# Fused adaLN block: group 0's maxima sent before a copy, query steps among the score blocks, output product and first feed-forward steps in halves

## Chip, cores and metric

The kernel runs on the 8 cores of one Trainium2 chip, each with its own share of the tokens and no exchange between them. The metric is the device time in microseconds (us) of the slowest core. The kernel before took 791.42 us as the median of 3 runs (791.35, 791.42 and 793.52). The engines are TensorE (PE; PEld are its weight loads), VectorE (DVE), ScalarE (ACT), GpSimd (POOL) and SyncE (SP), which issues most transfers.

## The reference

```
mod = (silu(c) @ wmod) -> sa, ca, ga, sb, cb, gb          # ga, gb: magnitude at least 0.25
h = layernorm(x) * (1 + ca) + sa                          # x: 2048 x 1024
q, k, v = h @ Wq, h @ Wk, h @ Wv                          # 32 query heads, 8 key groups, 32 wide
q, k = rope(q), rope(k)
x = x + ga * (softmax(causal(q k^T / sqrt(32))) v) @ Wo
h = layernorm(x) * (1 + cb) + sb
g = h @ Wg + h @ g_lora_a @ g_lora_b                      # Wg, Wu, Wd: 4-bit codes times absmax
u = h @ Wu + h @ u_lora_a @ u_lora_b                      # 2752 wide, LoRA rank 16
y = relu(g) * u
out = x + gb * (y @ Wd + y @ d_lora_a @ d_lora_b)
```

## The kernel before

Each core owns 256 tokens in two halves of 128 (one low, one high tile of the sequence) and computes keys and values for all the tokens that they may see. All matmuls on activations are float32 or float32r. The order on each engine is written out by hand as one instruction stream per engine; the streams meet only at semaphores, and each engine carries out its own in order. The stages, with times of the profiled core:

- Up to about 189 us: modulation sums, layer norm, keys and values of 8 blocks, and the queries. The queries of the 256 own tokens are made in four "uses" of two 128-wide tiles; one use is 16 steps of `query_step` (two tiles by 8 contractions). The last, `EARLY_USES + 2`, makes the tiles of groups 6 and 7.
- 189 to 206: the score blocks of group 0. `score_block(0, j)` for nine `j` (pairs of a "high" and a "var" block for four heads, then one for the diagonals) writes one of two PSUM buffers, from which VectorE takes row maxima (`row_max`, which counts up `s_used`). `turn_max(0)` turns the negated maxima, VectorE copies them to `mrow` (`copy_max`), and ScalarE's queue sends them into `qs` as an additional row (`store_max`).
- 206 to 217: the last query use, its copy to SBUF on ScalarE (`copy_kq`), then the attention loop begins. Its first `scores` needs the row of maxima (`row_in`) and that copy (`raw_ready`).
- 217 to 457: 8 groups of 17 steps: `scores`, exp on ScalarE, `values`, with the next group's score blocks between. ScalarE and VectorE decode the 4-bit weights beside it: a unit is a 128 x 1024 piece of one weight; six Prelu passes on ScalarE (`line`), three operations on VectorE (`decode`). 33 of the 66 units are written to DRAM (`stash`).
- 459 to 508: output product into `y_ps[t]` (t is the token half, two column halves each), gate and residual (`y_t`, `x1`), layer norm, turning (`wide_ps`), modulation on ScalarE (`modulate_own`, into `h2`), and the LoRA product `z`. ScalarE has five units to decode around it.
- 508 to 765: 22 feed-forward steps: `gate_and_up(i)` into `gu_ps[i % 3]` (32 passes of 256 columns in the profile, and the LoRA part), relu on ScalarE, the product of relu and up on VectorE (`x3`, counted by `x3_done`), and two steps later `down(i - 2)`. Steps 1, 3, 5, ... use weights decoded meanwhile, the others stashed ones. ScalarE's stream after the copy of `z` is three units of decoding, the relu of step 0, two more units, the relu of step 1, and so on.
- The end: gate row of `gb`, the last down products, output.

The semaphore `o_done` counts finished parts of the output product; it also frees the space in which `d_ring` lies, for SyncE's loads and VectorE's decoding. In the profile one float32 matmul shows as two passes.

## Time and profile before

| | before |
|---|---|
| median of 3 runs | 791.42 us |
| the profiled execution | 792.39 us |
| its span, slowest core (core 2) | 790.2 us |
| spans of the 8 cores | 783.0 to 790.2 us |
| TensorE busy | 729.0 us, 92% |
| ScalarE busy | 570.1 us, 72% |
| VectorE busy | 516.7 us, 65% |
| mean granted TensorE clock, core 2 | 0.968 |

The profile is of one execution. Its own time (792.39) is the span from first to last instruction and 2.2 us around it. Matmuls are pipelined, so a start-to-start distance is read as a pass's cost, not the duration of one. A granted clock of 1.00 is 2.4 GHz, 0.50 is 1.2 GHz. "Idle before" names what ended the wait.

### The profile page before, as it was taken

The numbers are of one execution on the slowest core, as the hardware profiler recorded it, in microseconds if no ns is written. First come the engines' busy times: TensorE is split into PE (matmuls) and PEld (weight loads), VectorE is DVE, ScalarE is ACT, GpSimd is POOL, SyncE is SP. The second block draws the span as 40 slices with busy tenths as digits, with TensorE's granted clock in tenths as the row PEclk, the third lists the DMA queues.
The fourth block names the chain that finished last, engine by engine and source line by source line (L and its number), as shares of the span: only waits on it lengthen the run. The fifth ranks groups of instructions, "written<-read, shape, count | busy, mean of one in ns | idle before, by whom it ended". The sixth has DMA issues, their size and how long they took to land.

```text
span 790.2 us, 8184 instructions; the slowest of 8 cores (783.0 to 790.2 us)
## 1 busy us (share of the span) xinstructions
PE 729.0 (92%) x2750; PEld 460.8 (58%) x2750; DVE 516.7 (65%) x820; ACT 570.1 (72%) x690; POOL 41.8 (5%) x80
## 2 busy tenths in 40 slices
PE   0559999998799999999999997699999999999997
PEld 0448888886663453554544433477676676676652
DVE  6678889766396999998998658344453736464002
ACT  1116877746089989889889699499999999995000
POOL 0001100001001011020221000000000000000000
PEclk9999999998699999999999999699999999999995
DMA  8897988559177697888956855735766665381001
GB/s 256 280 312 225 300 263 270 176 138 262 53 210 208 203 274 184 271 235 234 297 167 235 277 175 182 206 102 161 239 203 188 190 196 148 112 250 35 0 1 53
DMA packets 68970, 153.58 MB, mean 194 GB/s; under 512 B 8256, under 2 KB 37024, under 8 KB 67904
## 3 DMA queue, kind: packets, MB, share of 16 engines
q1 hardware_dynamic: 60576, 123.25, 52.9%
q0 software_dynamic: 6864, 24.53, 9.5%
q10 hardware_dynamic: 1488, 5.28, 2.0%
q8 instruction: 22, 0.36, 0.2%
q14 instruction: 20, 0.16, 0.1%
HBM read 126.52 MB, written 26.48 MB: 194 GB/s over the span
## 4 chain that ended last, share of the span: by engine, by line
PE 81%; ACT 6%; DVE 6%; DMA 5%; issue 1%; DVEq 0%; ACTq 0%
PE ps L1359 20%; PE ps L1280 15%; PE ps L1373 11%; PE ps L1168 6%; PE ps L1182 6%; ACT dec_sb L649 5%; PE ps L1258 4%; PE ps L1229 4%; PE ps L1261 3%; PE ps L1363 3%; DMA wm_sb<-wmod_d 3%; PE ps L1223 2%; PE ps L1121 1%; PE ps L1134 1%; DVE wm_sb L870 1%
## 5 line engine op out<-in xcount | busy, mean ns | idle before, releaser
L649 ACT ACTIVATE dec_sb<-dec_sb,cuts_sb 128x1024 f32<-128x1024 f32 (+1 forms) x330 | 372.0, 1135 | 5.6
L1359 PE MATMUL ps<-h_sb,gu_ring_sb 128*128 128x256 f32 (+1 forms) x704 | 157.4, 382 | 0.0
L1359 PEld LDWEIGHTS ps<-h_sb,gu_ring_sb 128*128 128x128 f32 (+1 forms) x704 | 130.6, 188 | 20.3 <-issue 1.9
L765 ACT ACTIVATE pt_sb<-ps 128x512 f32<-128x512 f32 x136 | 81.3, 598 | 30.0 <-PE ps L1258 22.6
L1373 PE MATMUL ps<-d_ring_sb,x_sb 128*128 128x512 f32 (+1 forms) x176 | 89.9, 638 | 0.0
L1280 PE MATMUL ps<-pt_sb,v_fix_sb 128*64 128x512 f32 x160 | 85.4, 617 | 0.0
L1094 DVE SCALAR_TENSOR_TENSOR x_sb<-relu_sb,ps 128x256 f32<-128x256 f32 (+1 forms) x22 | 9.2, 420 | 111.7 <-ACT relu_sb L808 111.7
L832 DVE SCALAR_TENSOR_TENSOR dec_sb<-cod_sb,dec_sb 128x1024 f32<-128x1024 f32 (+1 forms) x66 | 80.6, 1220 | 1.5
L829 DVE TENSOR_SCALAR cod_sb<-cod_sb 128x1024 f32<-128x1024 int32 (+1 forms) x66 | 44.9, 680 | 47.0 <-ACT dec_sb L649 47.0
L649 ACT ACTIVATE dec_sb<-cod_sb,cuts_sb 128x1024 f32<-128x1024 int32 (+1 forms) x66 | 74.1, 1127 | 0.0
L870 DVE CUSTOM_DVE_ANT_0 wm_sb<-wm_sb,silu_c_sb 128x1024 f32<-128x1024 f32 x48 | 57.6, 1222 | 11.5 <-DMA wm_sb<-wmod_d 11.3
L1280 PE MATMUL ps<-pt_sb,v_var_sb 128*128 128x512 f32 x112 | 57.7, 595 | 0.0
L1373 PEld LDWEIGHTS ps<-d_ring_sb,x_sb 128*128 128x128 f32 (+1 forms) x176 | 31.0, 196 | 40.5 <-issue 40.5
L1168 PE MATMUL ps<-h_sb,wkv_sb 128*128 128x256 f32 x224 | 54.0, 380 | 0.0
L981 DVE TENSOR_REDUCE cand_sb<-ps 128x1 f32<-128x1024 f32 x32 | 39.0, 1219 | 20.9 <-PE ps L1223 20.8
L1182 PE MATMUL ps<-wkv_sb,h_sb 128*128 128x256 f32 x224 | 52.7, 380 | 0.0
L1258 PE MATMUL ps<-qs_sb,ks_sb 97*128 97x512 f32 x112 | 50.5, 532 | 0.2 <-ACT pt_sb L765 0.2
L1261 PE MATMUL ps<-qs_sb,ks_sb 97*128 97x512 f32 x80 | 44.9, 561 | 2.6 <-DMA ks_sb<-kones_d 2.5
L672 ACT ACTIVATE h_sb<-ps,mod_c_sb 128x256 f32<-128x256 f32 x56 | 31.4, 562 | 20.9 <-PE ps L1121 20.8
L1261 PEld LDWEIGHTS ps<-qs_sb,ks_sb 97*128 97x128 f32 x80 | 15.0, 187 | 53.4 <-issue 37.5
L1182 PEld LDWEIGHTS ps<-wkv_sb,h_sb 128*128 128x128 f32 x224 | 41.1, 191 | 4.7
L1121 PE MATMUL ps<-ident_sb,xn_sb 128*128 128x128 f32 x96 | 18.9, 281 | 26.6 <-DVE xn_sb L885 25.7
(138 smaller groups left out, 892.4 us busy)
## 6 DMA issues: line engine op xcount, KB each, us to landing
stash<-dec_sb SPq DMA_DIRECT2D x33, 512.0 KB, 4.9
wm_sb<-wmod_d POOLq DMA_DIRECT2D x32, 512.0 KB, 6.1
scl_sb<-dscale_d SPq DMA_DIRECT2D x44, 256.0 KB
gu_ring_sb<-stash SPq DMA_DIRECT2D x22, 512.0 KB, 5.7
cod_sb<-gcodes_d SPq DMA_DIRECT2D x21, 512.0 KB, 5.6
cod_sb<-ucodes_d SPq DMA_DIRECT2D x21, 512.0 KB, 5.4
cod_sb<-dcodes_d SPq DMA_DIRECT2D x21, 512.0 KB, 6.4
wm_sb<-wmod_d SPq DMA_DIRECT2D x16, 512.0 KB, 7.8
```

Of the source, the lines that this page charges most:

```text
L649: ins = act.activation(dec[b][0:rows, 0:cols], source[0:rows, 0:cols], ACT.Prelu, scale=scale, bias=cuts[0:rows, i:i + 1], alpha=alpha)
L765: act.activation(pt[at % PT_RING][:], st_ps[at % 2], ACT.Exp, scale=SCALE).then_inc(p_ready, 1)
L829: dve.tensor_scalar(clamped, code, LEAST, MOST, ALU.max, ALU.min).then_inc(clamp_done, 1)
L832: STT(chained, clamped, CHAIN_ZERO, chained, ALU.add, ALU.subtract).then_inc(t_done, 1)
L870: dve.tensor_tensor_reduce(w[:], w[:], silu_c[:], 1.0, 0.0, ALU.mult, ALU.add, mod_c[:, m, t:t + 1]).then_inc(mod_done, 1)
L1168: last = pe.matmul(kq_ps[use][:, part * OWN:(part + 1) * OWN], wkv[:, k, part * P:(part + 1) * P], h_of[b][:, k, :], start=(k == 0), stop= ...
L1182: last = pe.matmul(v_ps[b][:, t * DKV:(t + 1) * DKV], h_of[b][:, k, t * P:(t + 1) * P], wkv[:, k, DKV:2 * DKV], start=(k == 0), stop=(k == ...
L1258: last = pe.matmul(st_ps[at % 2], ks[b][:, first:first + P], q[t], start=(t == 0), stop=(t == 1))
L1261: last = pe.matmul(st_ps[at % 2], ks[b][:, j * P:(j + 1) * P], q[kind == "high"], start=True, stop=not diagonal)
L1280: pe.matmul(to, w, pt[at % PT_RING][:], start=(s < 2), stop=(s == NS - 1), skip_group_check=True).then_inc(p_used, 1)
L1359: last = pe.matmul(out, w[:, k * n:(k + 1) * n], h2[:, k, :], start=(k == 0 and u == G), stop=False, skip_group_check=True)
L1373: return pe.matmul(y_ps[t][:, half, :], x3[i % 3][0:n, t * P:(t + 1) * P], d_ring[i % D_RING][0:n, half * HALF:(half + 1) * HALF], start=( ...
```

## The change

There are three edits.

1. On ScalarE `store_max(0)` is issued ahead of `copy_kq(EARLY_USES + 2)`. On TensorE the first eight steps of the last query use stand one behind each of the first eight score blocks, the other eight stay behind `turn_max(0)`.
2. `o_done` is counted after each column half of the output product, and VectorE does gate, residual and statistics by column halves. The waits elsewhere count to 4 instead of 2.
3. Gate-and-up of steps 0 and 1 is made by token halves (`own_half`): step 0's first half behind the turning of the first token half, step 1's first half behind that of the second; then `z`; then the second halves, each with its LoRA part (`gate_lora`).

```
--- before.py
+++ after.py
@@ -546,7 +546,7 @@
                         load_unit(n)
                         sent = n + 1
                 load_step(2, (G, U))
-                sp.wait_ge(o_done, 2)
+                sp.wait_ge(o_done, 4)
                 for i in range(RING - 1):
                     load_step(i, (DN,))
                 for i in range(NF):
@@ -742,7 +742,6 @@
                 copy_kq(EARLY_USES)
                 lines([NBLK - 1])
                 copy_kq(EARLY_USES + 1)
-                copy_kq(EARLY_USES + 2)
 
                 def store_max(g):
 
@@ -751,6 +750,7 @@
                                   mrow[:].bitcast(F32)).then_inc(row_in[g % GROUP_BUFS], DMA)
 
                 store_max(0)
+                copy_kq(EARLY_USES + 2)
                 for g in range(NKV):
                     units = ahead(units_of_group, g)
                     if g == NKV - 1:
@@ -836,7 +836,7 @@
                         elif u == DN:
                             to = d_ring[step % D_RING]
 
-                            dve.wait_ge(o_done, 2)
+                            dve.wait_ge(o_done, 4)
                             if step >= D_RING:
                                 dve.wait_ge(d_used, step - D_RING + 1)
                         else:
@@ -1068,13 +1068,17 @@
                     decoded(range(units_before_x1[t], units_before_x1[t + 1]))
 
                     one = slice(t, t + 1)
-                    dve.wait_ge(o_done, t + 1)
                     dve.wait_ge(gates_copied, 1)
-                    chain.link(dve.tensor_tensor(y_t[t][:], y_ps[t].rearrange("p a n -> p (a n)"), ga_bc, ALU.mult))
-                    dve.wait_ge(xres_in, 2 * DMA)
-                    dve.tensor_tensor(x1[t][:], y_t[t][:], x1[t][:], ALU.add).then_inc(x1_ready, 1)
-                    dve.wait_ge(x1_ready, t + 1)
-                    chain.link(moments(dve, chain, x1[t][:], stats[:, t, :, :], mv[:, t, :]))
+                    for half in range(2):
+                        cols = slice(half * HALF, (half + 1) * HALF)
+                        dve.wait_ge(o_done, 2 * t + half + 1)
+                        chain.link(dve.tensor_tensor(y_t[t][:, cols], y_ps[t][:, half, :], ga_bc[:, cols], ALU.mult))
+                        dve.wait_ge(xres_in, 2 * DMA)
+                        dve.tensor_tensor(x1[t][:, cols], y_t[t][:, cols], x1[t][:, cols], ALU.add).then_inc(x1_ready, 1)
+                        dve.wait_ge(x1_ready, 2 * t + half + 1)
+                        last = dve.bn_stats(stats[:, t, half, :], x1[t][:, cols])
+                    chain.link(last)
+                    chain.link(dve.bn_aggr(mv[:, t, :], stats[:, t, :, :]))
                     dve.tensor_scalar(work[:, 0, one], mv[:, t, 1:2], EPS, None, ALU.add).then_inc(var_ready, 1)
                     dve.wait_ge(sqrt_done, NBLK + t + 1)
                     inverse_root(dve, chain, work[:, :, one])
@@ -1288,8 +1292,10 @@
 
                 for j in range(NMAX):
                     score_block(0, j)
+                    if j < KD:
+                        query_step(EARLY_USES + 2, j)
                 turn_max(0)
-                for step in range(2 * KD):
+                for step in range(KD, 2 * KD):
                     query_step(EARLY_USES + 2, step)
                 pe.wait_ge(raw_ready, len(KQ_USES))
                 pe.wait_ge(kones_in, 2 * DMA)
@@ -1320,21 +1326,7 @@
                                 pe.wait_ge(o_copied, NKV)
                             last = pe.matmul(y_ps[t][:, half, :], ctx_t[:, k, t * P:(t + 1) * P], wo[k][:, half * HALF:(half + 1) * HALF],
                                              start=(k == 0), stop=(k == KD - 1))
-                    last.then_inc(o_done, 1)
-                for t in range(2):
-                    pe.wait_ge(n2_ready, t + 1)
-                    pe.wait_ge(gates_copied, 1)
-                    for k in range(KD):
-                        last = pe.transpose(wide_ps[t][:, k, :], y_t[t][:, k * P:(k + 1) * P], ident[:])
-                    last.then_inc(n2_turned, 1)
-
-
-                pe.wait_ge(h2_ready, 2)
-                pe.wait_ge(lora_in, 3 * DMA)
-                for k in range(KD):
-                    last = pe.matmul(z_ps, lora_a[:, k, :], h2[:, k, :], start=(k == 0), stop=(k == KD - 1))
-                last.then_inc(z_done, 1)
-
+                        last.then_inc(o_done, 1)
                 def ready(i, u):
 
                     f = FEED[i]
@@ -1358,6 +1350,24 @@
                         for k in range(KD):
                             last = pe.matmul(out, w[:, k * n:(k + 1) * n], h2[:, k, :], start=(k == 0 and u == G), stop=False, skip_group_check=True)
                         last.then_inc(gu_used, 1)
+                    gate_lora(i)
+
+                def own_half(i, t):
+
+                    n = width(FEED[i])
+                    for u in (G, U):
+                        w = gu_ring[(2 * i + u) % (2 * RING)]
+                        if t == 0:
+                            ready(i, u)
+                        out = gu_ps[i % 3][0:n, u * OWN + t * P:u * OWN + (t + 1) * P]
+                        for k in range(KD):
+                            last = pe.matmul(out, w[:, k * n:(k + 1) * n], h2[:, k, t * P:(t + 1) * P],
+                                             start=(k == 0 and u == G and t == 0), stop=False, skip_group_check=True)
+                        if t == 1:
+                            last.then_inc(gu_used, 1)
+
+                def gate_lora(i):
+                    n = width(FEED[i])
                     pe.wait_ge(z_copied, 1)
                     pe.wait_ge(lora_b_in[i % RING], DMA * (i // RING + 1))
                     pe.matmul(gu_ps[i % 3][0:n, :], lora_b[i % RING][:, 0:n], z[:].rearrange("r u t -> r (u t)"),
@@ -1382,10 +1392,27 @@
                         last = low_half(i, t)
                     last.then_inc(d_used, 1)
 
+                for t in range(2):
+                    pe.wait_ge(n2_ready, t + 1)
+                    pe.wait_ge(gates_copied, 1)
+                    for k in range(KD):
+                        last = pe.transpose(wide_ps[t][:, k, :], y_t[t][:, k * P:(k + 1) * P], ident[:])
+                    last.then_inc(n2_turned, 1)
+                    pe.wait_ge(h2_ready, 1)
+                    own_half(t, 0)
+                pe.wait_ge(h2_ready, 2)
+                pe.wait_ge(lora_in, 3 * DMA)
+                for k in range(KD):
+                    last = pe.matmul(z_ps, lora_a[:, k, :], h2[:, k, :], start=(k == 0), stop=(k == KD - 1))
+                last.then_inc(z_done, 1)
                 for i in range(NF):
-                    gate_and_up(i)
+                    if i < 2:
+                        own_half(i, 1)
+                        gate_lora(i)
+                    else:
+                        gate_and_up(i)
                     if i == DOWN_LAG:
-                        pe.wait_ge(x1_ready, 2)
+                        pe.wait_ge(x1_ready, 4)
                     if i >= DOWN_LAG:
                         down(i - DOWN_LAG)
                 pe.wait_ge(x3_done, NF - 1)
```

On TensorE, in the score blocks of group 0, stood before (`ks_sb`, `qs_sb` are keys and queries of the group, `wq_sb` a query weight tile):

```order
L1223 MATMUL ps<-ks_sb,qs_sb 128x512 [waits tri_ready,kq_in0,h_ready,raw_ready]
L1223 MATMUL ps<-ks_sb,qs_sb 128x512
L1225 MATMUL ps<-ks_sb,qs_sb 128x128
L1226 MATMUL ps<-tri_bf_sb,ident_bf_sb 128x128
L1229 MATMUL ps<-ks_sb,qs_sb 128x384 x2
L1229 MATMUL ps<-ks_sb,qs_sb 128x512 x2
L1223 MATMUL ps<-ks_sb,qs_sb 128x512 [waits s_used]
L1223 MATMUL ps<-ks_sb,qs_sb 128x512
L1225 MATMUL ps<-ks_sb,qs_sb 128x128 [waits s_used]
```

Now a query matmul stands behind each block, and the first of them waits for its weights (`wq_late_in2`) with a var block behind it:

```order
L1227 MATMUL ps<-ks_sb,qs_sb 128x512 [waits tri_ready,kq_in0,h_ready,raw_ready]
L1227 MATMUL ps<-ks_sb,qs_sb 128x512
L1138 MATMUL ps<-h_own_sb,wq_sb 128x256 [waits wq_late_in2,v_copied]
L1229 MATMUL ps<-ks_sb,qs_sb 128x128
L1230 MATMUL ps<-tri_bf_sb,ident_bf_sb 128x128
L1233 MATMUL ps<-ks_sb,qs_sb 128x384 x2
L1233 MATMUL ps<-ks_sb,qs_sb 128x512 x2
L1138 MATMUL ps<-h_own_sb,wq_sb 128x256
L1227 MATMUL ps<-ks_sb,qs_sb 128x512 [waits s_used]
L1227 MATMUL ps<-ks_sb,qs_sb 128x512
L1138 MATMUL ps<-h_own_sb,wq_sb 128x256
L1229 MATMUL ps<-ks_sb,qs_sb 128x128 [waits s_used]
```

Eight of the sixteen matmuls have moved ahead of the turning of the maxima in this way.

On TensorE behind the output product, up to step 1 of the feed-forward part, stood before (`L1328` turns, `L1335` is `z`, `L1359` gate and up):

```order
L1328 MATMUL ps<-ident_sb,y_t_sb 128x128 [waits gates_copied,n2_ready]
L1328 MATMUL ps<-ident_sb,y_t_sb 128x128 x7
L1328 MATMUL ps<-ident_sb,y_t_sb 128x128 [waits gates_copied,n2_ready]
L1328 MATMUL ps<-ident_sb,y_t_sb 128x128 x7
L1335 MATMUL ps<-h_sb,lora_a_sb 48x256 [waits lora_in,h2_ready]
L1335 MATMUL ps<-h_sb,lora_a_sb 48x256 x7
L1359 MATMUL ps<-h_sb,gu_ring_sb 128x256 [waits gu_in0]
L1359 MATMUL ps<-h_sb,gu_ring_sb 128x256 x7
L1359 MATMUL ps<-h_sb,gu_ring_sb 128x256 [waits gu_in1]
L1359 MATMUL ps<-h_sb,gu_ring_sb 128x256 x7
L1363 MATMUL ps<-z_sb,lora_b_sb 128x512 [waits lora_b_in0,z_copied]
```

Now (`L1399` turns, `L1406` is `z`, `L1364` is `own_half`):

```order
L1399 MATMUL ps<-ident_sb,y_t_sb 128x128 [waits gates_copied,n2_ready]
L1399 MATMUL ps<-ident_sb,y_t_sb 128x128 x7
L1364 MATMUL ps<-h_sb,gu_ring_sb 128x128 [waits gu_in0,h2_ready]
L1364 MATMUL ps<-h_sb,gu_ring_sb 128x128 x7
L1364 MATMUL ps<-h_sb,gu_ring_sb 128x128 [waits gu_in1]
L1364 MATMUL ps<-h_sb,gu_ring_sb 128x128 x7
L1399 MATMUL ps<-ident_sb,y_t_sb 128x128 [waits gates_copied,n2_ready]
L1399 MATMUL ps<-ident_sb,y_t_sb 128x128 x7
L1364 MATMUL ps<-h_sb,gu_ring_sb 128x128 [waits w_done,h2_ready]
L1364 MATMUL ps<-h_sb,gu_ring_sb 128x128 x7
L1364 MATMUL ps<-h_sb,gu_ring_sb 128x128 [waits w_done]
L1364 MATMUL ps<-h_sb,gu_ring_sb 128x128 x7
```

The second turning now stands behind 16 half-width matmuls of step 0, and `z` behind 16 more of step 1; `z` and the remaining 32 follow, with the LoRA parts.

On ScalarE, at the same place as the first pair (`L686` is `copy_kq`, the DMA is `store_max(0)`, the last row the first exp), stood before:

```order
L649 ACTIVATE dec_sb<-dec_sb,cuts_sb 128x1024 [waits line_step] x5
L686 ACTIVATE raw_sb<-ps 128x512 [waits roped_ready,kq_done] x2
L750 DMA qs_sb<-mrow_sb 1x8x128 [waits mrow_ready]
L765 ACT_TABLE_LOAD
L765 ACTIVATE pt_sb<-ps 128x512 [waits st_done]
```

Now:

```order
L649 ACTIVATE dec_sb<-dec_sb,cuts_sb 128x1024 [waits line_step] x5
L686 ACTIVATE raw_sb<-ps 128x512 [waits roped_ready,kq_done]
L749 DMA qs_sb<-mrow_sb 1x8x128 [waits mrow_ready]
L686 ACTIVATE raw_sb<-ps 128x512 [waits roped_ready,kq_done]
L765 ACT_TABLE_LOAD
L765 ACTIVATE pt_sb<-ps 128x512 [waits st_done]
```

The transfer's issue stands between the last two copies instead of behind both.

## Rows read from the trace of the kernel before

**Rows 1.** The page: chain of work that ended last, share of the span by engine.

```profile
PE 81%; ACT 6%; DVE 6%; DMA 5%; issue 1%; DVEq 0%; ACTq 0%
```

**Rows 2.** Timeline, score blocks: start us, us, engine, line, operation [idle before <-releaser].

```profile
182.41 1.10 POOL L576 DMA_DIRECT2D wq_sb<-wq_d  x2 [6.42 <-PE ps L1134]
...
191.42 1.21 DVE L981 TENSOR_REDUCE cand_sb<-ps 128x1 f32<-128x1024 f32 x1
...
192.68 1.00 PE L1223 MATMUL ps<-ks_sb,qs_sb 96*128 96x512 f32 x2 [2.20 <-DVE cand_sb L981]
...
197.34 0.48 PE L1225 MATMUL ps<-ks_sb,qs_sb 96*128 96x128 f32 x1 [0.46 <-DVE var_max_sb L983]
...
199.59 1.23 DVE L983 TENSOR_REDUCE var_max_sb<-ps 128x8 f32<-128x1024 f32 x1 [1.17 <-PE ps L1229]
```

**Rows 3.** DMA issues from 180 to 218: count, KB each, median us to landing.

```profile
wq_sb<-wq_d POOLq DMA_DIRECT2D x2, 512.0 KB, 8.7
```

**Rows 4.** Timeline, end of the score blocks and start of the attention loop.

```profile
205.75 0.37 PE L1242 MATMUL ps<-ident_sb,nm_sb 128*8 128x128 f32 x1 [1.39 <-DVE nm_sb L996]
...
205.91 9.14 PE L1134 MATMUL ps<-h_own_sb,wq_sb 128*128 128x256 f32 x32
...
206.16 0.28 DVE L1003 CAST mrow_sb<-ps 8x128 fp32r<-8x128 f32 x1 [0.47 <-PE ps L1242]
...
215.10 0.60 ACT L686 ACTIVATE raw_sb<-ps 128x512 f32<-128x512 f32 x1 [23.88 <-PE ps L1134]
...
215.10 1.24 ACTq L750 DMA_DIRECT2D qs_sb<-mrow_sb  x1
...
217.56 0.47 PE L1261 MATMUL ps<-qs_sb,ks_sb 97*128 97x512 f32 x1 [2.51 <-DMA ks_sb<-kones_d]
```

**Rows 5.** Windows: length, busy of PE, PEld, DVE, ACT, POOL; then clock, DMA share, GB/s.

```profile
192.00:194.00 2.00, 1.18 (x3) 0.49 (x3) 2.00 (x3) 0.00 (x0) 0.00 (x0) 0.74 1.00 280
...
208.00:210.00 2.00, 2.00 (x6) 1.55 (x6) 0.00 (x0) 0.00 (x0) 0.00 (x0) 0.50 0.00 0
```

**Rows 6.** Timeline around the output product, up to the feed-forward steps.

```profile
478.55 1.28 ACT L665 ACT_TABLE_LOAD   x1
...
488.29 0.80 PEld L1328 LDWEIGHTS ps<-ident_sb,y_t_sb 128*128 128x128 f32 x7 [0.29 <-issue]
...
492.43 2.86 ACT L785 ACTIVATE h_sb<-ps,mod_c_sb 128x128 f32<-128x128 f32 x8
...
495.16 0.22 ACT L665 ACTIVATE work_sb<-work_sb 128x1 f32<-128x1 f32 x1
...
497.25 1.97 PE L1328 MATMUL ps<-ident_sb,y_t_sb 128*128 128x128 f32 x8 [7.92 <-DVE y_t_sb L1081]
...
502.20 6.00 PE L1335 MATMUL ps<-h_sb,lora_a_sb 128*48 128x256 f32 x16 [2.99 <-ACT h_sb L785]
...
502.41 1.23 DVE L853 TENSOR_TENSOR gu_ring_sb<-dec_sb,scl_sb 128x1024 f32<-128x1024 f32 x1
...
508.14 7.17 PE L1359 MATMUL ps<-h_sb,gu_ring_sb 128*128 128x256 f32 x32
...
508.25 0.76 ACT L799 ACTIVATE z_sb<-ps 16x256 f32<-16x256 f32 x2 [6.09 <-PE ps L1335]
```

**Rows 7.** Windows of 1 us in core 1, columns as in rows 5.

```profile
216.00:217.00 1.00, 0.00 (x0) 0.00 (x0) 0.00 (x0) 0.93 (x1) 0.00 (x0) 0.94 0.10 13
...
227.00:228.00 1.00, 1.00 (x5) 0.52 (x4) 0.21 (x1) 1.00 (x1) 0.00 (x0) 0.94 0.91 365
```

**Rows 8.** Timeline: products of relu and up, and the first two down products.

```profile
529.00 0.42 DVE L1094 SCALAR_TENSOR_TENSOR x_sb<-relu_sb,ps 128x256 f32<-128x256 f32 x1 [1.86 <-ACT relu_sb L808]
...
532.61 1.99 PE L1373 MATMUL ps<-d_ring_sb,x_sb 128*128 128x512 f32 x4
...
543.16 0.42 DVE L1094 SCALAR_TENSOR_TENSOR x_sb<-relu_sb,ps 128x256 f32<-128x256 f32 x1 [10.52 <-ACT relu_sb L808]
...
544.65 1.98 PE L1373 MATMUL ps<-d_ring_sb,x_sb 128*128 128x512 f32 x4
```

## The prediction

> **What bounds the kernel now.** I read the page's chain of work that ended last, then the timelines of the stretches in which TensorE has no work, then the granted clock of short windows there, and last the place in the feed-forward part where TensorE next waits for ScalarE. The chain is mostly TensorE [rows 1], so an edit pays where TensorE stands idle or runs at half clock, and only if nothing behind that place absorbs it. The reader should see two such places.
>
> The first is the start of the attention loop. The maxima of group 0 are turned at 205.75 and copied by 206.44, but ScalarE issues their transfer at 215.10, behind a copy that waits for the last query product (205.91 to 215.1); TensorE takes its first loop product at 217.56 [rows 4]. In the score blocks ahead of it TensorE and VectorE take turns: 2.20 us of idle before the block at 192.68, 0.46 us before that at 197.34 [rows 2]. The clock falls in the window 192 to 194 (mean 0.74, so from 2.4 to 1.2 GHz just before 193, after that idle) and is still 0.50 in the window 208 to 210 [rows 5].
>
> The second is the gap around the output product. The first token half is turned at 488.29, modulated by ScalarE from 492.43 to 495.3; the second is turned at 497.25, the LoRA product runs from 502.20 to 508.2 at mostly half clock, and full products of the feed-forward steps begin at 508.14 [rows 6].
>
> **The start of the loop: query steps among the score blocks, and the transfer ahead of the copy.** No work is added; eight of the last query's sixteen matmuls (16 passes of the profile) move forward. The first of them waits for weights: two loads are issued from 182.41 and land 8.7 us later in the median [rows 2, 3], so at about 191. The var block behind it on TensorE then ends near 192.65 instead of 190.5; VectorE begins its first reduction at 191.42 and wants that block at 192.64 [rows 2], so this new wait costs about nothing.
>
> After that I bound the course from both sides. At full clock VectorE sets the pace: eight reductions of 1.22 from 191.42 end at 201.2, and the last block with the combining takes 1.4 (TensorE's idle of 1.39 before the turning at 205.75 [rows 4]), so the turning comes at 202.6. Behind it are 16 passes of 0.22 (32 passes took 7.1 from 508.14 [rows 6]), so 3.5, and the copy with its start, 0.7 [rows 4]: the loop begins at 207.0. The transfer no longer counts: issued at 203.3, it needs 217.56 - 215.10 = 2.5 and is there at 205.8. The gain is 217.56 - 207.0 = 10.5.
>
> At half clock throughout, a pair of blocks takes 2.0 (var, from 197.34 to the reduction at 199.59 with its start taken off [rows 2]) and 0.86 (the two passes of the high block at 0.43) and twice 0.86 for the query steps, 4.6 in all. Three pairs, 1.5 for the diagonal block and 1.4 lead from 192.7 to the turning at 209.4. The query's rest takes 3.5 and what the slow clock adds: the same kind took 9.14 for 32 passes instead of 7.0 [rows 4], so 2.1 more. With the copy the loop begins at 215.8: a gain of 1.8.
>
> I take the course between them: the clock falls as before, but TensorE now has query work between the blocks, and before it was such work without a pause that brought the clock back, after some 4.2 us (the 2.1 above, doubled). One slow pair then ends near 196.4, its reduction at 197.6; four reductions of 1.22 and 1.4 give the turning at about 204.2, and 3.5 and 0.7, with the small steps between, give 208.8. The gain is **8.7**. From here to the output product TensorE is busy practically all the time and ScalarE's and SyncE's work follows it, so I keep this in full; behind the moved transfer SyncE's key loads of group 2 also start that much earlier, in a stretch without other transfers. A second gain is not counted: in core 1, whose TensorE is idle at the same place, the clock fell in the window 216 to 217 and rose only in 227 to 228 [rows 7]. Core 1 is not the slowest.
>
> **The output product by halves.** VectorE does the same work in half tiles, each with its own start. For the first token half the square root waits for ScalarE's table load, which starts at 478.55 straight behind its decoding; for the second the root at 495.16 comes straight behind the modulation; neither row has idle time before it [rows 6]. So nothing is gained, and a few tenths of additional VectorE time are hidden by the same ScalarE work: **0**.
>
> **The first two steps by token halves.** Each gate-and-up product of 32 passes of 256 columns becomes two of 32 passes of 128 columns, and all weights are loaded twice. No row shows such a pass of ordinary matmul. The nearest below is the transposes, with weights of the same shape and 128 columns: seven loads in 0.80 us, 0.11 each [rows 6]; the nearest above is the whole-width pass, 0.22. I take 0.11, since the transposes have both shapes; 3.5 for a half product. Between the ends is the mean recorded duration of such a load, 0.19 at these lines.
>
> Order from 495.3, in before's times less the shift above: half product of step 0, which begins at half clock. The LoRA product took 6.0 for 16 passes instead of 3.5, so its slow part was 5.0; the query gave 4.2; with 4.6 the half product takes 3.5 + 2.3 and ends at 501.1. This delays the second turning from 497.25; it takes 1.0, ScalarE's modulation 2.9, to 505.1. TensorE meanwhile does step 1's half (its second weights are ready at 503.64 [rows 6]) to 505.5, then the LoRA product at full clock, 3.5, to 509.0. ScalarE's copy of it starts at 509.1 instead of 508.25: **0.85 late**. TensorE has two half products and twice 1.05 left before step 2, so it gets there at 518.1 instead of 524.4, **6.3 early**.
>
> This is where the gain goes. ScalarE decodes without a pause from that copy on, and its relu of step 0 comes in that row of work. VectorE's product from it is ready at 529.42, TensorE's down product starts at 532.6; for step 1 it is 543.58 against 544.65 [rows 8]. So TensorE may come forward by 3.2 and then by only 1.1. With ScalarE 0.85 late it waits 4.1 us before the first down product and 2.1 before the next, and leaves 1.07 - 0.85 = **0.2** early. If the clock falls in the wait of 4.1, a slow stretch of 4.6 adds 2.3, which takes the place of the second wait: about 0. I take 0.1.
>
> **Sum.** 8.7 + 0 + 0.1 = 8.8 off the profiled execution's own 792.39 (span 790.2 and 2.2 around it) is 783.6. The median of the runs is 0.97 below that execution, so I predict **782.6**.
>
> **A rule against this change.** The trace shows weight loads of the full array back to back under running matmuls: 32 whole-width passes follow each other at 0.22, and the turning's seven loads take 0.11 each [rows 6]. The Trainium skill, TensorE: Matmul & The Clock Gate, "The mechanism", says that a weight load overlaps a running matmul only where their row groups differ. By that rule a half-width pass would pay load and stream one after the other. The rows on whole-width passes speak against it.
>
> **The rivals.**
> (a) *Half-width passes pay load and stream in turn; slower than before.* The place is the four half products of steps 0 and 1; the price is 0.19 + 0.107 (half of 0.214 for 256 columns), 0.30 a pass. First half product 9.5 + 2.3, to 507.1; turning, second half, LoRA product: 521.1; two more halves: step 2 at 542.2, 17.8 late; the sum is 17.8 - 8.7 = 9.1 slower, **800.5**. It decides from 0.23 a pass. For it: no row has such a pass. Against: the turning's 0.11. Chance 0.05.
> (b) *Loads bound the pass at their recorded 0.19.* LoRA copy 5.9 late, step 2 4.0 late; ScalarE's lateness less 1.1 decides, 4.8: **787.5**. Chance 0.10.
> (c) *The clock stays down through score blocks and query.* Gain 1.8 instead of 8.7: **789.5**. For it: it stayed down for 17 us there; against: the idle time is filled. Chance 0.08.
> (d) *The clock falls in the 4.1 us wait and stays down as in core 1*, about 10.2 us, so 5.1 lost: 2.35 early becomes 2.75 late: **785.4**. Chance 0.10.
> (e) *ScalarE does not bind.* The 6.3 are kept: **776.4**. Rows 8 speak against it. Chance 0.05.
>
> **Numbers.** My case has 0.62, with its own range 779.5 to 785 (10.5 instead of 8.7 below, a longer slow stretch above). Below 0.3% (2.4 us) a measurement of this kernel can't tell a change from none, so (c) is "same", (a) is "slower", all else is faster: 0.87, 0.08, 0.05. The range 778.5 to 788.5 leaves out (a), (c) and (e), 0.18; its ends are a little wider than the cases, as the eight cores' spans lie 7 us apart.
>
> **What would show it.** The transfer issued within 0.5 us of the copied maxima; under 1.5 us of TensorE idle before the first loop product, 8 to 10.5 earlier than 217.56; query passes between score blocks at full clock from about 197. The square roots no earlier against ScalarE's decoding. Half-width passes at 0.11. Two idle times of TensorE, about 4 and 2 us, before the first two down products, put down to VectorE's product or ScalarE's relu. It is wrong if those waits are missing, if the half products take over 5 us at full clock, or if the clock is 0.50 over the whole score phase.

## The result, and the profile after

The changed kernel takes 782.65 us in the median of 10 runs (778.82 to 784.93), the kernel before 792.26; the ratio of the two is **0.9875**, 95% interval 0.9854 to 0.9895. Forecast were 782.6 and, for the profiled execution alone, 783.6; it took 783.9, with a span of 781.8 (core 1; the cores lie from 773.3 to 781.8). The total agrees closely; one of its three terms does not. In many executions, of every kernel told below and of the one before, two or more neighbouring cores ended some 15 us or more later (core 4 of edit 3 alone had a mean clock of 0.81 for over 100 us), so comparisons leave such executions out or, for kernels that had hardly any others, such cores, and then a dash stands for the ratio.

The chain of work that ended last, from the page of after (the line that answers to [rows 1]):

```profile
PE 78%; ACT 9%; DMA 7%; DVE 4%; issue 2%; DVEq 0%; ACTq 0%
```

TensorE's share of the chain is a little smaller, that of ScalarE and of the transfers a little larger. The answers to [rows 2, 4], from the timelines of the slowest core (start, us, engine, line, operation, idle before and its releaser):

```profile
190.57 0.67 PE L1138 MATMUL ps<-h_own_sb,wq_sb 128*128 128x256 f32 x2 [1.92 <-DMA wq_sb<-wq_d]
...
192.87 1.23 DVE L983 TENSOR_REDUCE var_max_sb<-ps 128x8 f32<-128x1024 f32 x1 [1.09 <-PE ps L1233]
...
203.87 0.27 PE L1246 MATMUL ps<-ident_sb,nm_sb 128*8 128x128 f32 x1 [1.39 <-DVE nm_sb L996]
203.97 3.62 PE L1138 MATMUL ps<-h_own_sb,wq_sb 128*128 128x256 f32 x16
...
204.54 1.10 ACTq L749 DMA_DIRECT2D qs_sb<-mrow_sb  x1
207.63 0.60 ACT L686 ACTIVATE raw_sb<-ps 128x512 f32<-128x512 f32 x1 [17.23 <-PE ps L1138]
...
208.28 0.50 PE L1265 MATMUL ps<-qs_sb,ks_sb 97*128 97x512 f32 x1 [0.69 <-ACT raw_sb L686]
```

The transfer of the maxima is issued 0.67 us after the turning, 16 passes stand behind it, and TensorE waits 0.69 us for the copy and for nothing else. The loop begins at 208.28; forecast was 208.8. The first two rows are the wait for weights that I had priced at nothing: the first query step waits 1.92 us, and VectorE behind it 1.09. Over the cores the first of these waits is 1.27 to 2.29 us.

The clock in the score blocks is not the same in all cores. Windows of after (length, busy of PE, PEld, DVE, ACT, POOL; clock, DMA share, GB/s), first core 1, then core 2:

```profile
192.00:194.00 2.00, 2.00 (x6) 1.54 (x6) 1.13 (x1) 0.00 (x0) 0.00 (x0) 0.50 1.12 283
194.00:196.00 2.00, 2.00 (x10) 1.65 (x9) 1.32 (x2) 0.00 (x0) 0.00 (x0) 0.80 1.01 176
...
192.00:194.00 2.00, 2.00 (x11) 1.75 (x11) 1.77 (x3) 0.00 (x0) 0.00 (x0) 1.00 0.98 272
```

In cores 1 and 3 it falls to half and is back near 195; in the six others it stays at 2.4 GHz there. Before, it fell in all eight and stayed down to the turning [rows 5 for core 2].

The answers to [rows 6, 8], core 1:

```profile
483.35 2.88 ACT L785 ACTIVATE h_sb<-ps,mod_c_sb 128x128 f32<-128x128 f32 x8
...
486.28 6.44 PE L1364 MATMUL ps<-h_sb,gu_ring_sb 128*128 128x128 f32 x32 [6.08 <-ACT h_sb L785]
492.56 1.04 PE L1399 MATMUL ps<-ident_sb,y_t_sb 128*128 128x128 f32 x8
493.43 3.74 PE L1364 MATMUL ps<-h_sb,gu_ring_sb 128*128 128x128 f32 x32
497.10 3.65 PE L1406 MATMUL ps<-h_sb,lora_a_sb 128*48 128x256 f32 x16
...
500.79 0.76 ACT L799 ACTIVATE z_sb<-ps 16x256 f32<-16x256 f32 x2 [4.24 <-PE ps L1406]
...
515.25 5.89 ACT L649 ACTIVATE dec_sb<-dec_sb,cuts_sb 128x1024 f32<-128x1024 f32 x5
521.16 0.39 ACT L808 ACTIVATE relu_sb<-ps 128x256 f32<-128x256 f32 x1
...
522.10 3.37 PE L1383 MATMUL ps<-d_ring_sb,x_sb 128*128 128x512 f32 x4 [3.54 <-issue]
...
525.55 2.13 PE L1383 MATMUL ps<-d_ring_sb,x_sb 128*128 128x512 f32 x4
...
536.23 1.98 PE L1383 MATMUL ps<-d_ring_sb,x_sb 128*128 128x512 f32 x4 [0.37 <-DVE x_sb L1098]
```

The half products exist and TensorE comes early, but it waits 3.54 us ahead of the first down product: ScalarE's relu (521.16), from which VectorE makes that product's input, stands straight behind decoding. ScalarE's copy of the LoRA product starts 17.44 us after its first modulation (483.35); before it was 15.82 [rows 6] in core 2 and 15.1 to 15.8 over the cores.

Stretch by stretch, over all eight cores of one profiled execution each:

```
                                        before          after           forecast (one core)
first score block to turning            16.1 to 17.1    14.1 to 16.1    15.5
turning to first loop product           11.6 to 12.6    4.4             4.6
first loop product to output product    241.4 to 246.9  241.5 to 242.3  unchanged
output product to first modulation      33.2 to 33.3    33.2 to 33.3    unchanged
first own turning to 2nd down product   55.6 to 56.4    56.7 to 57.4    0.1 less
```

Along the slowest cores (2 before, 1 after) the difference in span of 8.4 is: 8.4 from the first score block to the loop, 0.8 because core 1 came to that block earlier (the cores differ there by 4.9 before), less 0.7 in the feed-forward part and 0.2 between.

### The profile page after: what moved, and what is told of

It is laid out like the page before. It is cut to its first block, busy times and chain, and to the rows that moved or that the text cites. A ratio compares the mean times of both kernels' runs of the same rounds, so it can differ in the third digit from the quotient of the medians.

```text
span 781.8 us, 8320 instructions; the slowest of 8 cores (773.3 to 781.8 us)
## 1 busy us (share of the span) xinstructions
PE 725.6 (93%) x2814; PEld 461.6 (59%) x2814; DVE 517.1 (66%) x824; ACT 571.6 (73%) x690; POOL 41.9 (5%) x80
## 4 chain that ended last, share of the span: by engine, by line
PE 78%; ACT 9%; DMA 7%; DVE 4%; issue 2%; DVEq 0%; ACTq 0%
PE ps L1351 16%; PE ps L1284 14%; PE ps L1383 11%; ACT dec_sb L649 8%; PE ps L1172 6%; PE ps L1186 6%; PE ps L1262 4%; PE ps L1233 4%; PE ps L1265 3%; DMA wm_sb<-wmod_d 3%; PE ps L1138 3%; PE ps L1373 2%; PE ps L1227 2%; DMA qs_sb<-mrow_sb 2%; PE ps L1125 2%
## 5 line engine op out<-in xcount | busy, mean ns | idle before, releaser
L1351 PE MATMUL ps<-h_sb,gu_ring_sb 128*128 128x256 f32 (+1 forms) x640 | 143.1, 382 | 0.0
L1351 PEld LDWEIGHTS ps<-h_sb,gu_ring_sb 128*128 128x128 f32 (+1 forms) x640 | 118.4, 187 | 17.9 <-issue 0.8
L1383 PE MATMUL ps<-d_ring_sb,x_sb 128*128 128x512 f32 (+1 forms) x176 | 91.5, 647 | 3.9 <-issue 3.5
L1265 PEld LDWEIGHTS ps<-qs_sb,ks_sb 97*128 97x128 f32 x80 | 14.9, 187 | 52.0 <-issue 33.0
```

The source lines that it names most:

```text
L1265: last = pe.matmul(st_ps[at % 2], ks[b][:, j * P:(j + 1) * P], q[kind == "high"], start=True, stop=not diagonal)
L1351: last = pe.matmul(out, w[:, k * n:(k + 1) * n], h2[:, k, :], start=(k == 0 and u == G), stop=False, skip_group_check=True)
L1383: return pe.matmul(y_ps[t][:, half, :], x3[i % 3][0:n, t * P:(t + 1) * P], d_ring[i % D_RING][0:n, half * HALF:(half + 1) * HALF], start=( ...
```

## The experiments

A kernel's span is also given as the mean over all cores with a mean clock above 0.96. For the kernel before that is 784.2, 784.3 and 784.1 in the three groups of runs, so it can be compared across them. For the changed kernel it is 776.1 (88 cores). The standard error of these means is 0.3 to 0.7, so a difference of 1 us between two variants is not clear of noise in them. The stretches are of one profiled execution each.

```
run               ratio to before   mean span  block to  turning  turning to  turning to
                  (95%)             (cores)    turning   to loop  LoRA copy   2nd down
before            1                 784.2(122) 16.1-17.1 11.6-12.6 19.2-20.0  55.6-56.4
changed           0.9875(.985-.990) 776.1(88)  14.1-16.1 4.4      21.1-21.6   56.7-57.4
changed, again    -                 775.2(26)  14.1-16.2 4.4      21.1-21.8   56.9-57.3
edit 1 alone      0.9878(.985-.990) 773.9(44)  14.1-16.1 4.4      19.0-20.6   55.4-57.0
 interleave only  -                 777.8(64)  14.1-16.3 6.3-7.5  19.3-20.4   55.7-56.8
 store first only 0.9954(.993-.998) 779.7(74)  16.1-17.1 9.3-10.5 19.1-20.6   55.5-57.0
edit 3 alone      -                 784.4(33)  16.1-17.1 11.2-13.5 21.1-21.2  56.4-57.3
relu 1st, changed 0.9866(.982-.991) 771.9(40)  14.1-16.4 4.4      21.1-21.6   54.4-54.9
relu 1st, before  0.9998(.998-1.002)784.0(88)  16.2-17.1 11.3-12.9 19.4-20.6  55.8-57.0
z first           -                 773.8(24)  14.3-14.8 4.4      20.8-21.5   56.2-56.9
z and relu first  -                 771.6(38)  14.1-16.2 4.4      20.9-21.9   54.2-55.2
gate half only    0.9843(.981-.988) 771.7(39)  14.1-16.0 4.4      18.3-19.2   53.7-54.6
 and relu first   0.9803(.977-.984) 769.6(42)  14.1-16.2 4.4      18.0-19.2   51.3-52.5
 and steps 1 late -                 769.6(36)  14.1-16.9 4.4      18.1-18.6   51.4-51.9
```

In the fourth and fifth columns "turning" is that of the maxima, in the last two that of the first own token half. The expectations call ScalarE's copy of the LoRA product "z copy". Where they count it "after h1", and in the 51.5 to 52.2 of the first one, they count from ScalarE's first modulation, 4.14 us behind that turning. The theory after the first comparison: edit 1 carries the whole gain, edit 2 nothing, and edit 3 costs something, since ScalarE's chain of copy, decode lines and relu ends last.

**Edit 1 alone** (both its parts, none of 2 and 3).

> Edit 1 alone (group 0's maxima sent ahead of the copy, last query product's first half between the score blocks). Theory (edit 1 carries the whole gain, edit 2 gives nothing, edit 3 costs because ScalarE's chain of gates binds): 8.9 to 9.9 us less than before, so about 782.5, and 0.7 less than the changed kernel. Rival A (edit 3 costs nothing, as predicted: the two kernels differ by 0.1): equal to the changed kernel within 0.2. Rival B (edit 3 gains and edit 1 is smaller than its stretch shows): 1 us or more above the changed kernel. From the h1 turning to the second down product 51.5 to 52.2 us as before by all three.

Its mean span is 10.3 below before, a little more than expected, and 1.3 to 2.2 below the changed kernel; the second down product comes 56.4 after the turning in the mean of the eight cores, against 57.0. Rival B falls. Rival A falls less clearly: five of the eight cores stand at 56.65 to 57.0, where the changed kernel's range begins. Medians of runs (781.52 here) cannot separate 1 us.

**Edit 3 alone.**

> Edit 3 alone (first two feed-forward steps by token halves). Theory: 0.5 to 1.0 us slower than before, z copy 16.9 to 17.5 us after h1 (15.1 to 15.8 before), second down product about 0.9 later counted from h1. Rival A (ScalarE late by no more than the slack it has): within 0.2 us. Rival B (TensorE's early start in step 2 is kept to the end): 5 to 6 us faster.

The mean span is 784.4 against 784.2, which does not tell a cost of 0.6 from none, but the second down product stands at 56.7 in the mean against 56.1 and ScalarE's copy 16.9 to 17.0 behind the modulation, as expected. So edit 3 costs 0.6 in this stretch here and 0.5 between "edit 1 alone" and the changed kernel; nothing of the forecast 0.1 gain and nothing of rival (e)'s 6.3.

**The relu ahead of the decode lines**, in the changed kernel and in the kernel before:

```diff
-                    lines(units[:1])
                     act.wait_ge(up_done, i + 1)
                     ...
-                    lines(units[1:])
+                    lines(units)
```

> The changed kernel, with ScalarE's relu of each feed-forward step issued ahead of the first unit of decode lines that stood before it. Theory (in the first steps what holds the down products is ScalarE's queue, not TensorE): the start that edit 3 gives TensorE is let through in part, 3 to 6 us less than the changed kernel, about 778. Rival A (the gates themselves, one a step on ScalarE and VectorE, set the pace whatever their order): within 0.5 us of the changed kernel. Rival B (the decode unit moved behind the relu makes the weights of a later step late): 1 us or more slower than it.

> The kernel before, with the same order of relu and decode unit. Control for the run above. Theory: before edit 3 the relu's input is not there earlier than the decode unit ends by more than its slack, so within 1 us of before. Rival A (the order matters by itself, with or without edit 3): 3 us or more faster, as in the run above.

On the changed kernel the second down product comes 2.4 us earlier (54.6 against 57.0 in the mean) and the mean span falls by 3.3 to 4.2, of which what exceeds 2.4 stands behind that product, where fewer cores ran slow at the end (last section); on the kernel before, nothing. That is the forecast's main claim on edit 3 tested by removal: the start that edit 3 gives TensorE was held back by ScalarE's queue, and only with edit 3 is there a start to let through. The end of the stretch is then another one; in core 1 of that run:

```profile
513.97 1.96 PE L1382 MATMUL ps<-d_ring_sb,x_sb 128*128 128x512 f32 x4 [1.57 <-issue]
...
523.25 3.72 PE L1350 MATMUL ps<-h_sb,gu_ring_sb 128*128 128x256 f32 x16 [1.71 <-DVE gu_ring_sb L852]
```

There TensorE waits 1.57 before the first down product, and then 1.71 for weights of step 3 that are decoded later because the relu went first.

**The LoRA product ahead of step 1's half product**, alone and with the relu first:

> The changed kernel, with the first half of step 1's gate and up products issued behind the LoRA product z instead of ahead of it, so that z and ScalarE's copy of it come one half product (3.7) earlier. Theory (edit 3 lost its gain because it put that half product ahead of z): z copy about 13.5 us after h1 (16.9 to 17.5 in the changed kernel, 15.1 to 15.8 before); from the h1 turning to the second down product 53 to 54.5 us (before 56 to 57, changed kernel 57); the kernel 2 to 3.7 us less than the changed one. Rival A (the decode lines behind the copy set the pace, so an earlier copy changes nothing): within 0.5 us of the changed kernel. Rival B (the clock falls in a wait that is moved, and takes it back): z copy early, second down product not.

> The run above and the relu order of the earlier run together. Theory: the two are in a row on ScalarE (copy, decode lines, relu), so the first adds up to what the second gave (h1 turning to second down product 54.4): about 51 us. Rival (weights of step 3, decoded late because relu went first, now bind: TensorE already waited 1.7 for them there): no more than 0.5 us below the earlier relu run, 54 or above, and the wait for the weights 3 us or longer.

This theory fell. Counted from the first turning, the LoRA copy came at 20.8 to 21.5, where the expectation made it some 17.6; moving 3.7 us of products from ahead of it brought 0.3 at most (21.1 in the mean of two cores, against 21.5 in the changed kernel and 21.3 in its second run). The mean span of 773.8 is 1.4 below that of the changed kernel in the same group, within twice the standard error of the difference. In core 2:

```profile
481.03 6.17 PE L1364 MATMUL ps<-h_sb,gu_ring_sb 128*128 128x128 f32 x32 [6.02 <-ACT h_sb L785]
487.04 1.04 PE L1399 MATMUL ps<-ident_sb,y_t_sb 128*128 128x128 f32 x8
491.07 3.65 PE L1407 MATMUL ps<-h_sb,lora_a_sb 128*48 128x256 f32 x16 [3.00 <-ACT h_sb L785]
```

TensorE simply idles 3.00 us for ScalarE's modulation, which the half product had filled. What is late is the second turning, behind a first half product of 6.17 us at half clock. With the relu first too, the stretch is that of the relu alone (54.2 to 55.2): its rival's number, though not by its mechanism, as the weights are not waited for and the first down product now follows TensorE's own work and no longer its input. In core 1 of that run it has no idle time ahead of it:

```profile
520.87 1.98 PE L1382 MATMUL ps<-d_ring_sb,x_sb 128*128 128x512 f32 x4
```

**Only the gate half of step 0's half product ahead of the second turning** (16 passes instead of 32), its up half behind that turning, step 1 whole. The new argument names the part, gate at `t = 0` and up at `t = 1`:

```diff
-                    own_half(t, 0)
+                    own_half(0, 0, (t,))
...
-                    if i < 2:
+                    if i < 1:
```

> The changed kernel with less ahead of the second turning: between the turnings only the gate half of step 0's first-half product (16 passes, not 64), its up half behind the second turning, step 1 whole and at its old place. Theory (what made ScalarE's z copy late is the second turning, issued behind a half product that runs at the lower clock for 6 us; not the half product behind it): second turning 9 to 10.5 us after the first (before 8.96, changed kernel 11.3 to 13.4), z copy 18 to 19 after the first turning (before 19.2 to 20.0, changed kernel 21.1 to 21.6), second down product 54.5 to 55.6 (before 55.6 to 56.4, changed kernel 56.7 to 57.4); the kernel 1.2 to 2.5 us below the changed one on cores that no slow clock disturbs. Rival (the clock: with fewer products ahead of z it is low when z runs, and z takes 6 us instead of 3.65): z copy at 20.5 or later, second down product 56 or later, no gain.

(Its "not 64" counts all passes that the changed kernel has ahead of the LoRA product; 32 of them are between the turnings.) In core 1:

```profile
480.75 3.65 PE L1364 MATMUL ps<-h_sb,gu_ring_sb 128*128 128x128 f32 x16 [6.02 <-ACT h_sb L785]
484.24 1.04 PE L1399 MATMUL ps<-ident_sb,y_t_sb 128*128 128x128 f32 x8
485.11 1.95 PE L1364 MATMUL ps<-h_sb,gu_ring_sb 128*128 128x128 f32 x16
488.27 3.65 PE L1406 MATMUL ps<-h_sb,lora_a_sb 128*48 128x256 f32 x16 [1.21 <-ACT h_sb L785]
...
527.34 2.67 PE L1383 MATMUL ps<-d_ring_sb,x_sb 128*128 128x512 f32 x4 [2.03 <-DVE x_sb L1098]
```

The second turning came at 10.6 (expected 9 to 10.5), the copy at 18.3 to 19.2 and the second down product at 53.7 to 54.6, at the early end of its range and below; the mean span fell by 3.5 to 4.4, more than expected; 2.7 of it is this stretch, and in the profiled execution no core ran slow at the kernel's end (last section). The half that stays ahead still takes its slow clock, but it now costs 3.65 and not 6.44 (16 passes, not 32). What holds TensorE is again ScalarE's queue (2.03), so the relu's order should add:

> The run above with ScalarE's relu ahead of the decode unit. Theory (the two waits stand in a row on ScalarE, so both gains add): first turning to second down product 51.3 to 53.5 (54.2 to 54.9 with the relu order and edit 3 as it is); the kernel 3 to 5 us below the changed one. Rival (TensorE's own work and the decoded weights of step 3 bind by then): 54 or above, no more than 0.5 below the earlier relu run.

It adds 2.3 (52.0 in the mean, not 54.3), and the wait before the second down product is gone, here in core 0:

```profile
515.67 1.98 PE L1382 MATMUL ps<-d_ring_sb,x_sb 128*128 128x512 f32 x4
...
519.58 7.39 PE L1350 MATMUL ps<-h_sb,gu_ring_sb 128*128 128x256 f32 x32
...
527.95 1.98 PE L1382 MATMUL ps<-d_ring_sb,x_sb 128*128 128x512 f32 x4
```

This version beats both kernels: 774.9 us where the kernel before takes 790.1 (medians, with executions left out as said), ratio 0.9803 (0.9770 to 0.9835), whose interval does not touch the changed kernel's. These are three executions of it; its mean span is 5.5 to 6.4 below the changed kernel, more than the 3 to 5 expected.

**Query steps one score block later**, on top of it:

> The run above, with the query steps behind score blocks 1 to 8 instead of 0 to 7. Theory (the first query step waited up to 1.9 us for its weights, and VectorE 1.1 behind it, where the clock was low): no wait for the weights there, first score block to turning 0.5 to 1.5 us shorter in cores whose clock falls there and at most 0.3 in the others; the rest as the run above, so 4 to 6 us below the changed kernel. Rival (the wait was covered, and the step behind block 8 now ends after the last short blocks' inputs are ready): first block to turning the same or up to 0.7 longer.

The wait for weights shrank to 0.9 us and less in the four cores that are compared. Three of them, at full clock, took 14.1 to the turning. In core 6 the clock fell all the same, VectorE waited 1.16 and 1.47 us, and it took 16.9, 0.8 more than core 1 of the changed kernel. The mean span is the same, and so is the way to the turning in the mean of eight cores, 14.9; here the rival was right. Without the change of place the wait was not free, though. Two cores of the changed kernel, both at full clock, first core 2, then core 5:

```profile
189.00 0.67 PE L1138 MATMUL ps<-h_own_sb,wq_sb 128*128 128x256 f32 x2 [1.27 <-DMA wq_sb<-wq_d]
...
191.10 0.67 PE L1138 MATMUL ps<-h_own_sb,wq_sb 128*128 128x256 f32 x2 [2.29 <-DMA wq_sb<-wq_d]
```

The first took 14.11 to the turning, the second 15.05. So a wait for weights of 2.3 us cost 0.9 us more than one of 1.3, and what the later steps take off in such cores they lose in those whose clock falls.

**The two parts of edit 1**, each alone:

> Of edit 1 only the interleaving: the first half of the last query product between the score blocks; the maxima's store still behind the copy on ScalarE. Theory (the product's 8 us are hidden in TensorE's idle time, and the store must then run the copy's 2 us sooner for the rest of the gain): 7 to 8 us less than before; from the turning to the first loop product 6.2 to 6.6 (changed kernel 4.41, before 11.3 to 12.9). Rival (the interleaving alone gives all, since the copy is then early): 4.4 there and the same time as edit 1 alone.

> Of edit 1 only the order on ScalarE: the store of group 0's maxima issued ahead of the last copy, all 16 query steps still behind the turning. Theory (store, its landing and the copy behind the query product end side by side, and the copy comes last): the first loop product now waits for the query product and its copy alone, turning to loop 9.5 to 10.6 (before 11.3 to 12.9), the kernel 1.8 less than before. Rival A (the store's landing was never what ended last): 0. Rival B (the store's order alone gives most of edit 1): 4 or more.

Interleaving alone: 6.5 less in mean span, a little below its range, and 6.3 to 7.5 from turning to loop. What ends TensorE's wait is then the transfer, as in this row of its core 6; the second row is a window of its core 1:

```profile
206.34 0.47 PE L1261 MATMUL ps<-qs_sb,ks_sb 97*128 97x512 f32 x1 [2.69 <-DMA qs_sb<-mrow_sb]
...
208.00:210.00 2.00, 2.00 (x6) 1.71 (x6) 1.80 (x3) 2.00 (x3) 0.00 (x0) 0.50 1.23 277
```

After that idle time (2.60 to 3.72 us) the clock falls to half at the loop's start in three of the four cores compared and the loop takes 244.6 to 245.4, not 241.5; in core 6 it does not fall after 2.69 us. The store alone: 9.3 to 10.5 to the loop, about as expected, yet 4.4 less in mean span, more than the 1.8 expected and the number of its rival B. Of this, 2.2 is the way from the turning to the loop and 1.0 the loop: 241.5 to 242.4 in all eight cores, where before it was 246.0 and 246.9 in two. The rest is not assigned. So the moved transfer gives its 2 us, and it cuts TensorE's idle time ahead of the loop, in which the clock falls, to 0.69 us. The two parts alone add up to 10.9, edit 1 gave 10.3.

## Why the prediction was right, and where it was not

- **Edit 1, right in mechanism, a little small.** Forecast 8.7 from the first score block to the loop; 8.4 along the slowest cores, 9.6 in the mean of eight (28.9 to 19.3). The transfer no longer counts, query passes at full clock from about 196, TensorE's last wait 0.69: all as written. The "course between the bounds" describes cores 1 and 3; the six others took the course of full clock, which I held as a bound: 14.1 to 15.1 to the turning.
- **"This new wait costs about nothing": wrong.** The weights came about when forecast, but in core 1 the clock fell before 192 and not near 193, and the query step with the var block behind it took 2.3 us, not 1.5. TensorE waited 1.92 and VectorE 1.09. At full clock the wait cost 0.9 in cores 5 and 7 (15.05 and 15.01 to the turning) and about nothing in the cores that waited least (14.11 in core 2). It stands inside the 8.4 to 9.6 that edit 1 gave; moving the steps one block later gained nothing in the mean.
- **The second gain "not counted"** was there: with the idle time gone the loop no longer ran slow in cores 1 and 5 (246.0 and 246.9 before). They were not the slowest, so the time hardly shows it; the mean does.
- **Edit 2, 0: as forecast** by the stretch from output product to modulation, 33.2 to 33.3 in every core of the kernel before, of the changed kernel, and of edit 1 alone, which lacks edit 2. It was not run by itself.
- **Edit 3, the missed term.** Forecast 0.1 gained, measured 0.5 to 0.9 lost. The failed step is "ScalarE's copy of it starts 0.85 late": it was 1.6 late, 0.5 more than the 1.07 of slack that the forecast itself read from [rows 8]. Of its parts, the first half product took 6.44 instead of 5.8, so the second turning stood 9.2 after the modulation, not 8.7; each half-width pass took 0.117 (3.74 for 32), not 0.11; and the LoRA product 3.65, not 3.5. Behind it the course is as forecast: TensorE early (5.0 us at step 2, forecast 6.3), a wait of 3.54 (forecast 4.1) and a second one (0.37; forecast 2.1). The second is short because the clock did fall in the first (down product of 3.37 instead of 1.96), and that cost nothing in core 1, since the next down product waits for its input anyway. In core 2 the clock stayed at half longer, and there is no second wait; from the copy of the LoRA product to the second down product it took 36.3 us, where core 1 took 35.4. The second token half of its first down product:

```profile
522.22 3.06 PE L1383 MATMUL ps<-d_ring_sb,x_sb 128*128 128x512 f32 x4
```

- **The rivals.** (a) and (b) fall by the passes. For the half product at 493.43 (3.74 us for 32 passes, above) the loads are:

```profile
493.33 3.65 PEld L1364 LDWEIGHTS ps<-h_sb,gu_ring_sb 128*128 128x128 f32 x32
L1364 PEld LDWEIGHTS ps<-h_sb,gu_ring_sb x96: 186/192/192, 493.3 to 509.0; 128*128 128x128 f32 x96
```

  32 loads that are recorded with 192 ns each stand in 3.65 us, 0.114 each, so a recorded load time is no price per pass: loads overlap each other as well as matmuls. The rule of the Trainium skill, TensorE: Matmul & The Clock Gate, "The mechanism" (a load overlaps only where row groups differ), would make it load and stream in turn, an estimated 0.30 a pass as in rival (a); these full-array passes at 0.117 disagree with it, and the measurement decides. (c) did not happen; (d)'s clock did fall, but in core 1 it was nearly back in the next down product (525.55, 2.13 us), and in core 2 it was 0.50 for some 7 us, not ten, which cost that core 0.8; (e) is refuted in this kernel, and the relu runs show that its gain was partly there to be had (with both reorders the second down product is 4.1 earlier than in the kernel before).
- **The total** is close partly by luck: 0.8 of an early score block in the slowest core, which no step forecast, stands against the 0.8 missed on edit 3. And the medians of ten runs differ by 9.6, not by the 8.8 forecast, since the kernel before came out at 792.26 in them and not at 791.42.

## What to carry to other kernels

When work is put into the gap ahead of an instruction that another engine waits for, price it at the clock of that gap and count what then queues behind it: here 32 passes ahead of a turning cost 6.4 us, 16 cost 3.65, and only the latter paid. A start won on one engine is worth the slack of the engine that releases the next step, so read that slack first and move the releaser's queue (here a relu behind decode lines) in the same change. An idle time just ahead of a long busy loop can cost more than its length, since the loop may begin at half clock.

## What the hardware showed that was not expected

The clock also falls while TensorE has work without pause. At the end of the kernel, core 1 of the changed kernel, and under it core 6 for the same work:

```profile
765.00:770.00 5.00, 5.00 (x7) 1.30 (x5) 2.46 (x4) 0.00 (x0) 0.00 (x0) 0.50 0.28 105
...
766.16 7.49 PE L1383 MATMUL ps<-d_ring_sb,x_sb 128*128 128x512 f32 x8
...
763.06 3.89 PE L1383 MATMUL ps<-d_ring_sb,x_sb 128*128 128x512 f32 x8
```

Both cores come from products with 16 and 64 rows; one then runs at 0.50 and the other does not. From the second down product to the end that makes 245.6 against 239.6 us, and since the kernel's time is that of its slowest core, such a core mostly sets it. In the profiled executions it struck 3 of 8 cores before, 5 after (a sixth for 1.7 us), 2 of "edit 1 alone", none with the gate half only, 1 with the relu first too, and 2 of the 4 cores compared with the query steps later. This may be part of why the changed kernel lies 1.3 to 2.2 above "edit 1 alone" in mean span while the stretch of edit 3 accounts for 0.5. That edit 3 makes it likelier is not shown: edit 3 alone had it in none of the six cores compared. What decides it stays open.
